# A graph-attention layer: the low part of the scaled x subtracted on GpSimd in place of VectorE

**Profile.** How to read it: one execution, slowest core, us unless ns; L and a number is a source line. 1 busy time by engine, 2 the same in 40 slices (tenths; PEclk the granted TensorE clock), 3 DMA queues, 4 the chain that set the end, 5 groups by cost and what they waited for, 6 DMA issues and landing times.

```text
span 235.2 us, 4136 instructions; the slowest of 8 cores (230.9 to 235.2 us)
## 1 busy us (share of the span) xinstructions
PE 213.0 (91%) x1624; PEld 204.6 (87%) x1624; DVE 204.2 (87%) x323; ACT 180.3 (77%) x223; POOL 4.4 (2%) x15
## 2 busy tenths in 40 slices
PE   5839953999999999999999999999999999999940
PEld 5514953999999999999999999999999999999920
DVE  0319987999999999999999999999999999984671
ACT  2139887999989898989898989889999985553430
POOL 1000000000000000000000000000000000000130
PEclk9985999599999999999999999999999999999996
DMA  5999599999997858575577575759491000000221
GB/s 145 184 296 277 216 245 320 323 331 323 314 337 268 247 202 240 209 268 180 141 308 268 181 268 183 263 183 337 178 336 46 1 3 0 3 0 0 70 68 53
DMA packets 10648, 45.93 MB, mean 195 GB/s; under 512 B 1152, under 2 KB 3712, under 8 KB 6784
## 3 DMA queue, kind: packets, MB, share of 16 engines
q1 hardware_dynamic: 10624, 45.62, 59.4%
HBM read 44.57 MB, written 1.05 MB: 194 GB/s over the span
## 4 chain that ended last, share of the span: by engine, by line
PE 78%; DMA 13%; ACT 3%; DVE 2%; issue 1%; SPq 1%; DVEq 0%; ACTq 0%
PE acc L600 25%; PE acc L601 25%; PE acc L608 25%; DMA adj_in<-adjT 13%; PE acc L140 2%; ACT P_hi L385 1%; ACT gates L354 1%; PE acc L133 1%; DVE y L176 1%; DVE stats L160 1%; DVE y L154 0%; SPq L307 0%; SPq L302 0%; ACT g L126 0%; DVE var_e L169 0%
## 5 line engine op out<-in xcount | busy, mean ns | idle before, releaser
L600 PE MATMUL acc<-Vx_hi,P_hi 128*128 128x258 f32 x512 | 128.5, 289 | 6.2 <-ACT P_hi L385 6.2
L601 PE MATMUL acc<-Vx_lo,P_hi 128*128 128x258 f32 x512 | 126.8, 286 | 0.0
L600 PEld LDWEIGHTS acc<-Vx_hi,P_hi 128*128 128x128 f32 x512 | 99.0, 193 | 7.1 <-issue 7.1
L601 PEld LDWEIGHTS acc<-Vx_lo,P_hi 128*128 128x128 f32 x512 | 98.7, 193 | 0.6 <-issue 0.5
L482 DVE SCALAR_TENSOR_TENSOR weights<-R_row,X,gates 128x1024 f32<-128x1024 f32 (+1 forms) x71 | 79.1, 1155 | 2.1 <-ACT gates L354 1.7
L491 DVE TENSOR_TENSOR P_lo<-weights,P_hi 128x2048 fp32r<-128x2048 f32 (+1 forms) x34 | 73.3, 2155 | 1.5 <-ACT P_hi L385 1.5
L385 ACT CAST P_hi<-weights 128x2048 fp32r<-128x2048 f32 (+1 forms) x34 | 61.3, 1804 | 17.0 <-DVE weights L482 16.9
L608 PE MATMUL acc<-Vx_hi,P_lo 128*128 128x258 f32 x512 | 68.0, 284 | 0.1
L354 ACT ACTIVATE gates<-adj_in 128x2048 uint8<-128x2048 int32 (+1 forms) x34 | 61.2, 1806 | 7.9 <-DMA adj_in<-adjT 7.8
L608 PEld LDWEIGHTS acc<-Vx_hi,P_lo 128*128 128x128 f32 x512 | 64.2, 189 | 0.3 <-DVE P_lo L491 0.3
L455 DVE SCALAR_TENSOR_TENSOR products<-x_in,wr_dst 128x256 f32<-128x256 f32 x64 | 24.2, 417 | 9.7 <-ACT wr_dst L397 9.7
(11 more groups left out here) (48 smaller groups left out, 62.0 us busy)
## 6 DMA issues: line engine op xcount, KB each, us to landing
adj_in<-adjT SPq DMA_DIRECT2D x30, 1024.0 KB, 7.0
x_in<-x SPq DMA_DIRECT2D x16, 512.0 KB, 6.1
adj_in<-adjT SPq DMA_DIRECT2D x4, 512.0 KB, 12.6
xT<-xT_own SPq DMA_DIRECT2D x2, 512.0 KB, 7.1
x_res<-x_own SPq DMA_DIRECT2D x1, 1024.0 KB, 13.5
out<-y SPq DMA_DIRECT2D x8, 128.0 KB, 1.9
w_in<-W SPq DMA_DIRECT2D x1, 256.0 KB, 4.1
wT_in<-WT SPq DMA_DIRECT2D x1, 256.0 KB, 10.3
```

The lines of the kernel that those rows point to most:

```text
L600: nc.tensor.matmul(m.acc[:, v, 0:WC], weight, Vx_hi[:, g % WR, place, :], start=(k0 + t == 0), stop=False)
L601: nc.tensor.matmul(m.acc[:, v, 0:WC], weight, Vx_lo[:, g % WR, place, :], start=False, stop=False)
```

**Timings so far.**

| What | Value |
|---|---|
| Time, median of 3 | 235.61 us |
| Profiled execution: span on its slowest core | 235.2 us (the cores: 230.9 to 235.2) |
| TensorE busy | 213.0 us, 91% |
| VectorE busy | 204.2 us, 87% |
| ScalarE busy | 180.3 us, 77% |
| GpSimd busy | 4.4 us, 2% |
| Chain that ended last | TensorE 78%, DMA 13%, ScalarE 3%, VectorE 2% |
| TensorE, VectorE and GpSimd busy from 60 to 200 us | 139.96, 140.00 and 0.00 us of 140 |
| Granted TensorE clock from 50 to 215 us | 1.00 |

**Task.**

```python
Wh = x @ W.T                                   # x: 8192 x 256, W: 256 x 256
s_i, s_j = Wh @ r[:256, 0], Wh @ r[256:, 0]
e = s_i[:, None] + s_j[None, :]                # 8192 x 8192
e = where(e >= 0, e, 0.2 * e)
e = where(adj == 0, -inf, e)
out = gelu(softmax(e, axis=1) @ Wh)
return layernorm(x + out)
```

**Patch.** From the second group on, `Vx_lo` is computed on GpSimd, one instruction of 128 x 1032 for each of the 15 groups, as soon as `Vx_hi` of the group is there and the slot is free. VectorE no longer has that instruction; the four subtractions of the first group stay on it. TensorE's wait and ScalarE's wait on `Vx_lo_ready` are unchanged.

```diff
@@ on_gpsimd
             pool.wait_ge(consts, 5)
+            pool.wait_ge(Vx_lo_ready, GT)
+            for g in range(1, NG):
+                pool.wait_ge(Vx_hi_ready, hi_count(GT * g + GT - 1))
+                if g >= WR:
+                    pool.wait_ge(multiplied, c.last_step_of(g - WR) + 1)
+                nc.gpsimd.tensor_tensor(Vx_lo[:, g % WR, :, :], Vx[:, g % 2, :, :], Vx_hi_read[:, g % WR, :, :],
+                                        ALU.subtract).then_inc(Vx_lo_ready, 1)
             fin.on_gpsimd(pool)
             pool.drain().then_inc(done, 1)
@@ on_vector
                 if i > 0:
                     low_weights(i - 1)
-                if k >= GT and k % GT == 0 and i < NS - 2:
-                    low_x(k, GT)
                 if k in (0, 2):
```

**Estimate beforehand.** TensorE was taken as the bound at 11.53 us a group, VectorE level beside it; blocked by GpSimd, VectorE needs 10.5 + 2.35 = 12.85 us, so 17.5 us less 2 and 1.0, some 14 us more. Forecast 248 us, range 234.3 to 251.

**Outcome.** The edit cost 6.3% of the run time.

The changed kernel takes 250.80 us (median of 4 runs, 250.31 to 251.10) against 235.73 us (4 runs, 235.52 to 235.99) for the kernel before in the same comparison: ratio 1.063, 95% interval 1.0615 to 1.0648, or 15.1 us slower. The profiled execution spans 249.3 us on its slowest core; the granted TensorE clock from 50 to 215 us is 1.00, as before.

The account below looks back on a forecast made before the run.

Parts of the forecast that it names:

- VectorE's relief: Taking the 1.23 us subtraction of each group off VectorE; claimed to bring back 1.0 us in the last nine steps.
- An estimate of 2.35 us: GpSimd's two-input instruction of 1,032 elements, put at 1.6 to 3.1 us from its 292 ns select and 104 ns memset.
- the forecast's own sum: From 47 to 203 us, 13.5 groups x 1.3 = 17.5 us, less 2 us and 1.0 us: some 14 us added.
- 10.5 us for what is left on VectorE: VectorE's work a group without the 1.23 us subtraction, against TensorE's 11.53 us.
- the 2 us of lead: VectorE's lead over TensorE, claimed gone after nine groups at 0.22 us lost a group; taken off the added time.
- the 1 us it lost before already: Last nine steps of the kernel before, at VectorE's pace of 5.876 us against 5.767: 9 x 0.109 = 1.0 us.
- a chance of 0.30: Chance of faster: engines read side by side or blocking is under 1 us a group, VectorE keeps its lead, 234.6 us.

**Why the prediction was right.**

**The cause.** While GpSimd does a subtraction that reads SBUF, a VectorE instruction with two inputs in SBUF doesn't run; it waits for the working time of GpSimd's instruction. The change frees 1.14 us of VectorE a group of four blocks (the step from one instruction's start to the next; its row says 1.23) and takes 2.22 us of it back as a hold-up: a small product that takes 0.42 us takes 2.64 when it meets GpSimd. VectorE then needs 12.88 us a group where TensorE needs 11.53, and TensorE waits for P_lo, the low part of the weights, in 14 steps. Two runs isolate this. With GpSimd only writing, 2.8 us a group and handing Vx_lo over in the same way, the kernel took 234.93 us. With the kernel before left whole and an unused two-input subtraction added on GpSimd, it took 259.94 us. The kernel before took 236.04 us beside both; the change takes 250.80, against 235.73 for the kernel before beside it.

**The bound was read rightly.** The forecast took TensorE at 11.53 us a group as the limit and VectorE as level with it, 11.75 us, so that VectorE's relief is worth 1 us and no more. With the subtraction taken away altogether the kernel took 234.83 us, 1.2 us less than the kernel before beside it (236.04). The forecast also said that the length of GpSimd's instruction is not on the path by itself, as Vx_lo is ready a group ahead: TensorE never waits for Vx_lo in the changed kernel.

**The price of the GpSimd instruction was right within a tenth, partly by luck.** An estimate of 2.35 us came from two small GpSimd instructions of other kinds, as the middle of 1.6 to 3.1 us; the hold-up measured 2.22 us. With the two ends of that estimate the forecast's own sum gives 5 and 25 us of added time, so its figure hung on the middle being right. It also took 10.5 us for what is left on VectorE, by the row of 1.23 us, where 11.79 - 1.14 = 10.65 us is left. The two errors cancel: 12.85 us a group were forecast, 12.88 measured. The two timelines of VectorE add up. The kernel before, from P_lo to P_lo one group on:

```profile
106.37 2.28 DVE L491 TENSOR_TENSOR P_lo<-weights,P_hi 128x2048 fp32r<-128x2048 f32 x1
108.57 1.23 DVE L497 TENSOR_TENSOR Vx_lo<-Vx,Vx_hi 128x1032 fp32r<-128x1032 f32 x1
109.71 0.42 DVE L455 SCALAR_TENSOR_TENSOR products<-x_in,wr_dst 128x256 f32<-128x256 f32 x1
...
118.16 2.28 DVE L491 TENSOR_TENSOR P_lo<-weights,P_hi 128x2048 fp32r<-128x2048 f32 x1
```

That is 118.16 - 106.37 = 11.79 us. Less 1.14, plus 2.22: 12.87 us, and the changed kernel's groups come 12.88 us apart. With half of the group on GpSimd it is 11.79 - 1.14 + 0.60 + 1.09 = 12.34, measured 12.35. VectorE's busy time tells the same. Each of the fifteen GpSimd instructions held one VectorE instruction: ten products (22.4 us in all), three instructions that make weights (6.3), one P_lo (1.4) and one short one-input instruction, S_cut (2.2), together 32.3 us. The 204.2 us before, less 15 x 1.14 = 17.1 for the subtractions, plus 32.3, is 219.4; the page after says 219.6.

**From the pace to the time.** 13.5 groups x 1.35 us = 18.2 us, less the 2 us of lead that VectorE had at first and the 1 us it lost before already, is 15.2 us; measured 15.1. The forecast's own sum, 17.5 less 3.0, is 14.5 us and was written as some 14, or 249.6 us; the time that it named was 248, set nearly 2 us under that with no row for it, which made it worse. The range of 234.3 to 251 held the time only just: the slowest of the four runs took 251.10 us.

**What the forecast left to a chance of 0.30** was that the engines read side by side, for 234.6 us. None of the fifteen subtractions of the changed kernel ran beside a two-input VectorE instruction without one of the two waiting. The Trainium skill ("SBUF — State Buffer", Who interferes with whom) says that a VectorE instruction with two SBUF inputs contends with a GpSimd one that reads SBUF and not with one that only writes it, and that the loser is blocked in full. The runs agree with both halves: a product went from 0.42 to 2.64 us beside the reading subtraction, and took at most 0.443 us in the kernel with the writing memsets.

Not settled: an unused subtraction of a tile from itself, of the same 1,032 elements, held VectorE for 1.71 us where the change's held it for 2.22. The inputs (one tile in place of two) and the output type both differ, and they weren't tried apart. Nor was a GpSimd instruction that reads SBUF and writes next to nothing.

**What to carry to other kernels.**

Work moved from VectorE to GpSimd isn't off VectorE when it reads SBUF and VectorE's own instructions have two SBUF inputs: charge VectorE the whole working time of the GpSimd instruction (here 2.15 ns an element for two tiles) in place of its own 1.1 ns, and compare that with the slack of the engine that bounds. Relieving an engine that is 100% busy but level with the bound may bring very little (1.2 us here). In a profile a held instruction looks busy, not idle, so look for a group whose mean rose (419 to 766 ns) with the same shape and count.

**What the runs showed of the hardware that was not expected.**

A waiting GpSimd instruction can get in between two VectorE instructions that are queued back to back: in the changed kernel it waited 0.76 us for the P_lo in progress and then went ahead of the product behind it. So a full VectorE doesn't starve GpSimd. But the two don't simply take turns by instruction. The last subtraction of the changed kernel let one P_lo pass and took 4.62 us, and the last unused subtraction added to the kernel before took 6.18 us: there VectorE's P_lo and Vx_lo both passed it at their plain lengths, and only the weights behind them were held (4.38 us against 2.73 for four). GpSimd's line and then VectorE's:

```profile
215.13 6.18 POOL L354 TENSOR_TENSOR idle<-other 128x1032 f32<-128x1032 f32 x1 [8.29 <-ACT Vx_hi L391]
```

```profile
216.12 2.28 DVE L503 TENSOR_TENSOR P_lo<-weights,P_hi 128x2048 fp32r<-128x2048 f32 x1
218.32 1.23 DVE L509 TENSOR_TENSOR Vx_lo<-Vx,Vx_hi 128x1032 fp32r<-128x1032 f32 x1
219.47 4.38 DVE L494 SCALAR_TENSOR_TENSOR weights<-R_row,X,gates 128x512 f32<-128x512 f32 x4
```

What decides which VectorE instruction lets GpSimd in is not settled by these runs.

Writes on GpSimd were free for VectorE's two-input instructions, but not for all of its work. In the kernel whose GpSimd only writes, the small one-input S_cut instruction (166 ns at its shortest) took up to 1.61 us when it met a memset. VectorE's timeline there, and then GpSimd's:

```profile
166.53 1.49 DVE L473 TENSOR_SCALAR S_cut<-S 128x4 f32<-128x4 f32 x1
167.96 2.29 DVE L502 TENSOR_TENSOR P_lo<-weights,P_hi 128x2048 fp32r<-128x2048 f32 x1
```

```profile
166.17 1.82 POOL L353 MEMSET idle<- 128x2064 f32 x1 [9.28 <-ACT Vx_hi L390]
167.94 0.99 POOL L354 MEMSET Vx_lo<- 128x1032 f32 x1
```

S_cut ends at 168.02, with the first memset (167.99), and the two-input P_lo then runs its plain 2.29 us beside the second one. The Trainium skill ("SBUF — State Buffer", Who interferes with whom) lists tensor_scalar among the instructions that can take the pair of ports that VectorE shares with GpSimd; this row agrees, with 1.49 us against 0.17. One S_cut of the changed kernel was held in the same way by the reading subtraction, at 2.39 us. All sixteen S_cut instructions took 8.0 us in all against 2.6 in the kernel before; it cost the kernel nothing that can be seen, since it had the time of the kernel in which GpSimd does neither (234.93 and 234.83 us).
